# Paced start and an uneven split at the end of a graph-aggregation kernel

### What does this kernel compute?

```python
def reference(x, adj, W):          # x 8192x128, adj 8192x8192, W 128, all float32
    hidden = x * W
    y = x + adj @ hidden
    m = mean(y, axis=-1); v = var(y, axis=-1)
    return (y - m) / sqrt(v + 1e-5)
```

### What does the change do?

Paced tiles are now 36 and not 24: each is split by ScalarE in 4 pieces and by VectorE in 2 (4 in the first 4 tiles). In them TensorE takes, chunk by chunk, the high product, the x-low product and the low product of the chunk two before, over the tile's border. Loads and splits of x for the first group come two tiles earlier. ScalarE's queue issues the first two 256 KB loads of A, where it issued one. The last 5 tiles (before: 3) are done for 384 rows, then for 128 (before: 256 and 256); the first 384 rows are normalized by ScalarE with a bias, and the last 128 rows are stored by one transfer.

```diff
-HALVED = 20
+HALVED = 32
+LAG = 2
-LAST = 3
+LAST = 5
+SPLIT = 3
...
-    HALVES = [(GROUPS - 1, 0, BLOCKS // 2), (GROUPS - 1, BLOCKS // 2, BLOCKS)]
+    ENDS = [(GROUPS - 1, 0, SPLIT), (GROUPS - 1, SPLIT, BLOCKS)]
...
-                    elif (t, i) != (0, 0):
+                    elif t or i >= 2:
                         sp.dma_start(raw[:, t, i], head[t, i]).then_inc(landed, 16)
...
-                if g == 0:
-                    load_x(k)
+                if t == 0:
+                    load_x(0)
+                elif (t + 2) % FIRST == 0 and t + 2 < FIRST * TPG:
+                    load_x((t + 2) // FIRST)
                 load(t)
...
+            def first_rows(g, b0, b1):
+                act.wait_ge(shift_made, 1)
+                act.wait_ge(rstd_made, unit(g, b0) + 1)
+                act.wait_ge(rows_stored, 16 * g)
+                for b in range(b0, b1):
+                    act.activation(o_sb[:, b], z_of(g, b), ACT.Identity, bias=shift[:, b:b + 1],
+                                   scale=rstd[:, b:b + 1]).then_inc(rows_made, 1)
...
             act.dma_start(raw[:, 0, 0], head[0, 0]).then_inc(first_loaded[0][0], 16)
+            act.dma_start(raw[:, 0, 1], head[0, 1]).then_inc(first_loaded[0][1], 16)
...
-            for half in HALVES:
-                take_root(*half)
-            store(GROUPS - 1, BLOCKS - 1, BLOCKS)
+            first, second = ENDS
+            take_root(*first)
+            first_rows(*first)
+            take_root(*second)
+            store(*second)
...
+            def high_chunk(t, c):
+                ...
+                pe.wait_ge(hi_made, high_made(t, slice(c, c + 1)))
+                pe.matmul(sums[:, g % BANKS], x_hi[:, k, c * F:(c + 1) * F], hi_of(t, c), ...)
+            def rest_chunk(t, c):
+                ...
+                pe.matmul(sums[:, g % BANKS], x_lo[:, k, c * F:(c + 1) * F], hi_of(t, c), ...)
+            def low_chunk(t, c):
+                g, k = tile_at(t, TPG)
+                pe.wait_ge(lo_made, made(t, c * len(pieces(t)) // CHUNKS))
+                mm = pe.matmul(sums[:, g % BANKS], x_hi[:, k, c * F:(c + 1) * F], lo_of(t, c), ...)
+                if c == CHUNKS - 1:
+                    mm.then_inc(tile_used, 1)
+
+            def paced_products(t):
+                if t == 0:
+                    for c in range(CHUNKS):
+                        if c < len(WARM):
+                            zeros(WARM[c])
+                        high_chunk(t, c)
+                        if c >= LAG:
+                            low_chunk(t, c - LAG)
+                    for c in range(CHUNKS):
+                        rest_chunk(t, c)
+                else:
+                    for c in range(CHUNKS):
+                        high_chunk(t, c)
+                        rest_chunk(t, c)
+                        behind = t * CHUNKS + c - LAG
+                        low_chunk(behind // CHUNKS, behind % CHUNKS)
...
-            for t in range(TILES - LAST):
+            for t in range(PACED):
+                paced_products(t)
+            for c in range(CHUNKS - LAG, CHUNKS):
+                low_chunk(PACED - 1, c)
+            for t in range(PACED, TILES - LAST):
                 products(t)
...
             for t in range(TILES - LAST, TILES):
-                mm = last_products(t, *second[1:], between=first if t == TILES - LAST else None)
+                mm = last_products(t, *second[1:], between=first if t == TILES - LAST + 1 else None)
```

More of the change, by code:

```diff
@@ L85, in epilogue_of @@
         return [g for g in range(GROUPS - 1) if epilogue_from(g) + after == t]
+    PACED = FINE + HALVED
     def parts(n):
@@ L90, in pieces, with last_bank @@
     def pieces(t):
-        return parts(CHUNKS if t < FINE else 2 if t < FINE + HALVED else 1)
+        return parts(CHUNKS if t < FINE else 2 if t < PACED else 1)
     def high_pieces(t):
-        return parts(CHUNKS if t < FINE + HALVED else 1)
+        return parts(CHUNKS if t < PACED else 1)
     def made(t, i=None):
-        done = sum(len(pieces(u)) for u in range(min(t, FINE + HALVED))) + max(t - FINE - HALVED, 0)
+        done = sum(len(pieces(u)) for u in range(min(t, PACED))) + max(t - FINE - HALVED, 0)
         return done + (len(pieces(t)) if i is None else i + 1)
     def high_made(t, chunks):
-        done = sum(len(high_pieces(u)) for u in range(min(t, FINE + HALVED))) + max(t - FINE - HALVED, 0)
-        return done + (chunks.stop if t < FINE + HALVED else 1)
+        done = sum(len(high_pieces(u)) for u in range(min(t, PACED))) + max(t - FINE - HALVED, 0)
+        return done + (chunks.stop if t < PACED else 1)
     WHOLE = [(g, 0, BLOCKS) for g in range(GROUPS - 1)]
-    HALVES = [(GROUPS - 1, 0, BLOCKS // 2), (GROUPS - 1, BLOCKS // 2, BLOCKS)]
+    ENDS = [(GROUPS - 1, 0, SPLIT), (GROUPS - 1, SPLIT, BLOCKS)]
     def unit(g, b0):
         return g + (1 if b0 else 0)
-    def last_bank(h):
-        return (GROUPS + h) % BANKS
+    def last_bank(e):
+        return (GROUPS + e) % BANKS
     with ExitStack() as ctx:
@@ L145, in resnorm_program @@
         rstd = sb("rstd", [P, BLOCKS], align=32)
+        shift = sb("shift", [P, BLOCKS], align=32)
         eps = sb("eps", [P, 1], align=32)
@@ L149, in resnorm_program, with end_turned, z_of @@
         turned = ctx.enter_context(nc.psum_tensor("turned", [P, BLOCKS * F], F32))
-        def half_turned(h):
-            return turned if h == 0 else sums[:, last_bank(2)]
+        def end_turned(e):
+            return turned if e == 0 else sums[:, last_bank(2)]
+        def z_of(g, b):
+            bs = slice(b * F, (b + 1) * F)
+            return z[:, bs] if g < GROUPS - 1 else end_turned(b // SPLIT)[:, bs]
         consts_loaded = sem("consts_loaded")
@@ L169, in resnorm_program @@
         eps_made = sem("eps_made")
-        half_summed = sem("half_summed")
+        end_summed = sem("end_summed")
         first_made = sem("first_made")
-        half_joined = sem("half_joined")
+        end_joined = sem("end_joined")
         z_made = sem("z_made")
@@ L180, in resnorm_program @@
         rstd_made = sem("rstd_made")
+        shift_made = sem("shift_made")
         rows_made = sem("rows_made")
@@ L189, in piece_landed @@
                 return first_loaded[t][i], 16
-            if t < FINE + HALVED:
+            if t < PACED:
                 return half_loaded[t % RAW][i], 16 * (t // RAW + (0 if t % RAW < FINE else 1))
@@ L200, in lo_of @@
         def lo_of(t, chunks):
-            if t < TILES - 1:
+            if t < TILES - 2:
                 return a_lo[:, t % LO, chunks]
-            return x_lo[:, CHUNKS:2 * CHUNKS][:, chunks]
+            return (x_lo if t == TILES - 1 else x_hi)[:, CHUNKS:2 * CHUNKS][:, chunks]
         block = ctx.enter_context(nc.Block())
@@ L244, in _ @@
                     store(*WHOLE[done])
-            store(*HALVES[0])
-            store(GROUPS - 1, BLOCKS // 2, BLOCKS - 1)
-            sp.wait_ge(rows_stored, 16 * (GROUPS + 2))
+            store(*ENDS[0])
+            sp.wait_ge(rows_stored, 16 * (GROUPS + 1))
         @block.scalar
@@ L299, in _ @@
                 g, k = tile_at(t, TPG)
-                if g == 0 and k > 0:
-                    split_x(k)
                 split_tile(t)
+                if (t + 2) % FIRST == 0 and t + 2 < FIRST * TPG:
+                    split_x((t + 2) // FIRST)
                 for done in epilogue_of(t, COPY_AFTER):
@@ L322, in split_tile @@
             def split_tile(t):
-                if LO <= t < TILES - 1:
+                if LO <= t < TILES - 2:
                     vec.wait_ge(tile_used, t - LO + 1)
@@ L342, in join @@
                 h = unit(0, b0)
-                vec.wait_ge(half_summed, h + 1)
+                vec.wait_ge(end_summed, h + 1)
                 vec.wait_ge(first_made, 1)
@@ L346, in join @@
                                          scalar=w_sb[:, 0:1], in1=yT[:, b0 * P:b1 * P],
-                                         op0=ALU.mult, op1=ALU.add).then_inc(half_joined, 1)
+                                         op0=ALU.mult, op1=ALU.add).then_inc(end_joined, 1)
             def residual(g):
@@ L352, in residual @@
                 vec.wait_ge(z_made, g + 1)
-            def z_of(g, b):
-                bs = slice(b * F, (b + 1) * F)
-                return z[:, bs] if g < GROUPS - 1 else half_turned(b // (BLOCKS // 2))[:, bs]
             def statistics(g, b0, b1):
@@ L386, in refine, with shift_of @@
                    .then_inc(rstd_made, 1)
+            def shift_of(g, b0, b1):
+                vec.wait_ge(rstd_made, unit(g, b0) + 1)
+                vec.scalar_tensor_tensor(out=shift[:, b0:b1], in0=moments[:, b0:b1, 0], scalar=-1.0,
+                                         in1=rstd[:, b0:b1], op0=ALU.mult, op1=ALU.mult).then_inc(shift_made, 1)
             def rows(g, b0, b1):
@@ L409, in _ @@
                     rows(*WHOLE[done])
-            first, second = HALVES
+            first, second = ENDS
             first_part(GROUPS - 1)
@@ L416, in _ @@
```

(49 more changed lines are left out.)

### What does the profiler show before the change?

One profiled execution on the slowest core, in us unless ns is written; L12 is line 12 of the kernel. 1 busy time (PEld: TensorE's weight loads), 2 busy tenths in 40 slices (PEclk: granted clock), 3 DMA queues, 4 the chain that ended last, 5 costly groups with the idle time before them and its releaser, 6 DMA issues.

```text
span 719.6 us, 8315 instructions
## 1 busy us (share of the span) xinstructions
PE 711.6 (99%) x3182; PEld 587.0 (82%) x3182; DVE 646.6 (90%) x585; ACT 525.0 (73%) x379; POOL 41.5 (6%) x20
## 2 busy tenths in 40 slices
PE   8999999999999999999999999999999999999997
PEld 6788788888888888888888888888888888888886
DVE  5898798888888889999999999999999999998997
ACT  7898777777777777767777767777767776777772
POOL 0111111111112200000000000000000000000000
PEclk9999999999999999999999999999999999999999
DMA  9999999999999999999999999999999999999980
GB/s 322 417 419 422 425 426 425 422 425 425 428 411 395 401 387 389 365 388 406 368 393 404 374 383 392 374 411 393 359 420 382 378 404 393 375 399 386 403 330 15
DMA packets 46983, 277.70 MB, mean 386 GB/s; under 512 B 5344, under 2 KB 6112, under 8 KB 17248
## 3 DMA queue, kind: packets, MB, share of 16 engines
q1 hardware_dynamic: 46656, 276.85, 96.8%
q10 hardware_dynamic: 288, 0.33, 0.1%
HBM read 272.96 MB, written 4.19 MB: 385 GB/s over the span
## 4 chain that ended last, share of the span: by engine, by line
PE 89%; DMA 7%; DVE 2%; ACT 1%; issue 0%; SPq 0%; DVEq 0%; ACTq 0%
PE sums L448 29%; PE sums L443 29%; PE sums L456 29%; DMA raw<-adj_l 7%; DVE a_lo L329 2%; PE turned L514 1%; ACT a_hi L267 1%; DMA raw<-head_l 1%; PE sums L498 0%; PE sums L492 0%; PE sums L489 0%; DVE stats L361 0%; DVE yT L345 0%; PE sums L514 0%; SPq L214 0%
## 5 line engine op out<-in xcount | busy, mean ns | idle before, releaser
L329 DVE TENSOR_TENSOR a_lo<-raw,a_hi 128x2048 fp32r<-128x2048 f32 (+2 forms) x286 | 587.6, 2073 | 64.4 <-ACT a_hi L267 61.8
L267 ACT ACTIVATE a_hi<-raw 128x2048 fp32r<-128x2048 f32 (+1 forms) x326 | 498.0, 1540 | 170.4 <-PE sums L448 152.8
L443 PE MATMUL sums<-a_hi,x_hi 128*128 128x512 f32 x1012 | 275.5, 391 | 0.8 <-ACT a_hi L267 0.8
L448 PE MATMUL sums<-a_lo,x_hi 128*128 128x512 f32 x1012 | 273.1, 390 | 0.4 <-DVE a_lo L329 0.4
L456 PE MATMUL sums<-a_hi,x_lo 128*128 128x512 f32 x1012 | 270.7, 389 | 0.0
L448 PEld LDWEIGHTS sums<-a_lo,x_hi 128*128 128x128 f32 x1012 | 189.9, 188 | 41.6 <-DVE a_lo L329 2.2
L443 PEld LDWEIGHTS sums<-a_hi,x_hi 128*128 128x128 f32 x1012 | 188.8, 188 | 41.6 <-ACT a_hi L267 1.8
L456 PEld LDWEIGHTS sums<-a_hi,x_lo 128*128 128x128 f32 x1012 | 190.0, 188 | 39.7
L318 POOL TENSOR_TENSOR x_lo<-x_sb,x_hi 128x512 fp32r<-128x512 f32 x16 | 41.3, 2579 | 210.1 <-ACT x_hi L255 210.1
L285 ACT ACTIVATE root<-moments,eps 128x4 f32<-128x4 f32 (+1 forms) x17 | 5.1, 297 | 17.7 <-DVE moments L366 17.7
L393 DVE TENSOR_SCALAR o_sb<-z,moments,rstd 128x128 f32<-128x128 f32 x60 | 16.7, 341 | 0.0
(11 more groups left out here) (40 smaller groups left out, 45.9 us busy)
## 6 DMA issues: line engine op xcount, KB each, us to landing
raw<-adj_l SPq DMA_DIRECT2D x232, 1024.0 KB, 7.7
raw<-adj_l SPq DMA_DIRECT2D x40, 512.0 KB, 12.7
raw<-head_l SPq DMA_DIRECT2D x15, 256.0 KB, 5.6
x_sb<-x_l SPq DMA_DIRECT2D x15, 256.0 KB, 10.7
out_l<-o_sb SPq DMA_DIRECT2D x15, 256.0 KB, 8.0
raw<-head_l ACTq DMA_DIRECT2D x1, 256.0 KB, 3.0
xT_sb<-xT_l SPq DMA_DIRECT2D x1, 256.0 KB, 9.8
x_sb<-x_l SPq DMA_DIRECT2D x1, 192.0 KB, 3.0
```

The costliest lines, as they stand in the source:

```text
L267: act.activation(hi_of(t, cs), raw[:, t % RAW, cs], ACT.Copy).then_inc(hi_made, 1)
L329: vec.tensor_tensor(lo_of(t, cs), raw[:, t % RAW, cs], hi_of(t, cs).bitcast(F32), ALU.subtract).then_inc(lo_made, 1)
L443: pe.matmul(sums[:, bank], x_hi[:, k, c * F:(c + 1) * F], hi_of(t, c), start=(k == 0 and c == 0), stop=False)
L448: mm = pe.matmul(sums[:, bank], x_hi[:, k, c * F:(c + 1) * F], lo_of(t, c), start=False, stop=(t == final and c == CHUNKS - 1))
```

### How long did it take before?

| | |
|---|---|
| median of the runs | 721.37 us |
| profiled execution, its own time | 721.64 us |
| its span | 719.6 us |
| TensorE busy | 711.6 us (99%), 3182 matmuls |
| VectorE busy | 646.6 us (90%) |
| ScalarE busy | 525.0 us (73%) |
| DMA | 277.70 MB, 386 GB/s in the mean, 416 to 426 GB/s from 30 to 200 us |
| granted TensorE clock | 1.00 up to 700 us, 0.95 over the last 20 us |
| mean duration of a weight load | 188 ns in the 512-column products, 139 ns in the transposes |

### What happened to the run time?

New time over old: 1.0025, so close to no change.

The changed kernel takes 722.72 us (median of 14 runs, 722.29 to 724.03); the kernel before, run beside it, takes 721.09 us. The ratio is 1.0025, 95% interval [1.0017, 1.0032]: slower by 1.8 us, 1.2 to 2.3. It lies inside the stated range, but on the other side of "no change".

The account below looks back on a forecast made before the run. The prediction took TensorE to bound the kernel, idle only at the two ends. Start -2.8, end matmuls +3.5 and work after the last matmul -1.0 summed to -0.3 us, so 721.1 us, range 717.8 to 726.5.

Parts of the forecast that it names:

- stated range: Whole kernel: predicted time between 717.8 and 726.5 us, around 721.1 us.
- The matmuls of the end: Last five tiles: 384-column matmuls at 0.173 us and 128-column ones held by weight loads at about 0.12, +3.5 us.
- The steps behind the last product: After the last matmul: one block instead of two in join, transpose, statistics, aggregation and rows, about -1.0 us.
- The strongest way to end slower: Last tiles: 128-column fp32r matmuls cost as much as 512-column ones, about 0.21 us; kernel 726.7 us; no separate chance given.
- The start: First paced tiles: most of 1.9 us of stalls removed, up to 1 us more in the first tile, -2.8 us.
- The forecast of no change: Whole kernel: terms sum to -0.3 us, 721.1 us; chances faster by over 0.2% 0.41, within 0.2% 0.24, slower 0.35.

### Why was the prediction wrong?

The measured outcome is a slowdown of 0.25% (721.09 to 722.72 us), and its main cause is the uneven split of the last five tiles: in a run of fp32r products of 128 columns each takes 0.111 us, the pace of their 128x128 weight loads. By columns alone it would be 0.067 us, and 60 of them make 2.7 us of difference. With the end's sizes alone put back (last three tiles, 256 and 256 columns) the kernel took 720.59 us beside 720.93 for the kernel before, ratio 0.9993 [0.9984, 1.0002]. So the end costs 2.3 us, and the start gives back about 0.5 us by that ratio, which its interval does not tell from nothing.

- **The matmuls of the end: right.** The prediction took 0.12 us per 128-column matmul from the weight loads of the transposes and came to +3.5 us (read one load at a time, the same transposes already gave 0.11); the trace has 0.111, and the stretch from the 252nd tile to the end of the last product grew from 14.45 to 17.54 us, +3.09. That the limit does not lie in the columns was shown by a run with 192, 64 and 128 columns in the three products: loads of all three began 0.44 to 0.45 us per four. The Trainium skill, page "TensorE: Matmul & The Clock Gate", section "LDWEIGHTS (loading the stationary operand)", gives a weight load as its columns over 1.2 in ns; an estimate from it is 107 ns for 128 columns. With that rule this trace agrees, with 111 to 112 ns. The Trainium skill, the same page, section "Back-to-back issue gap", gives about 81 ns per matmul of 128 columns, and here the measurement decides for fp32r: 0.111 us.
- **The steps behind the last product: right.** One block in place of two was forecast to save about 1 us of 5.7; it saved 0.79 (5.73 to 4.94 us).
- **The strongest way to end slower: it did not happen.** It had 128-column matmuls costing as much as 512-column ones, put at 0.21 us (0.227 us here), and 726.7 us in all. At 0.111 us each they don't.
- **The start: the step that failed.** The prediction counted −2.8 us: 1.9 us of stalls between the second and the 26th tile, most of them to be removed, and up to 1 us more in the first tile. In the profiled pair the 37th tile begins 0.50 us earlier, and the medians with the end's sizes put back give 0.3 to 0.5 us. Six traces have the new start or a variant of it. "First tile" is how much earlier than before the second tile begins, with the low products still owed counted at 0.2267 us each; "stalls" is what TensorE then loses up to the 37th tile.

| run | second tile begins | first tile | stalls | 37th tile |
|---|---|---|---|---|
| kernel before | 10.25 us | | 1.91 us | 107.36 us |
| changed kernel | 10.27 | −0.47 | 0.94 | 106.86 |
| end's sizes put back | 9.25 | 0.55 | 1.17 | 106.07 |
| 192, 64 and 128 columns at the end | 9.36 | 0.44 | 1.36 | 106.37 |
| second piece on SyncE's queue | 9.55 | 0.25 | 1.39 | 106.59 |
| x two tiles later | 9.03 | 0.77 | 1.44 | 106.12 |
| low products three behind, end's sizes put back | 9.04 | 0.53 | 0.94 | 105.86 |

Three parts make up the gap between 2.8 us and 0.3 to 0.5:

- The stalls went only in part; this is the larger miss. Of 1.9 us, 0.9 to 1.4 were left. In the changed kernel 0.63 of its 0.94 us fall in the sixth tile: VectorE's subtraction took 1.87 us for 1.21 while GpSimd's x_lo ran beside it, and low products only two chunks behind feel that. With the low products three behind (and the end's sizes put back) this wait is gone and the kernel took 720.09 us, ratio 0.9986 [0.9977, 0.9995] to the kernel before. With x loaded and split two tiles later TensorE waited for x_lo instead, and the kernel took 722.48 us. Another 0.2 to 0.7 us went at the fifth tile in all runs but that one, where TensorE comes earlier than the data: the DMA engines are full from 4 us on (mean busy share 1.02 to 1.06 up to 22 us), so a lead won in the first tile is partly lost again there.
- First tile. In four of the five traces with two loads of A on ScalarE's queue it came out 0.44 to 0.77 us better, where up to 1 us was forecast. In the changed kernel's own trace it was 0.47 us worse, because the fourth piece was split only from 8.09 us and TensorE waited 1.41 us for it; the other four have 7.07, 7.18, 6.85 and 6.86 us. With the second piece on SyncE's queue again the kernel took 722.91 us, no better.
- The base. The profiled execution of before that showed 1.9 us of stalls took 721.64 us, 0.6 above the 721.0 us of the medians since. Some of those stalls may be of that one execution; there is one trace of it, so this was not tested. The run with the end's sizes put back was caught the other way, at 720.23 us for a median of 720.59; if both deviations lie in the start, its 1.29 us at the 37th tile shrink to about 0.4, which is what the medians give.

The forecast of no change rested on two terms of about equal size with opposite signs. The one read from rows of the same kind of work (weight loads, 128-column operations) held within 0.4 us; the one that took every stall of one trace as removable was off by 2.3.

What stays open: what delays the fourth piece in the changed kernel's profiled run, and why three executions with the same start reach the 37th tile up to 0.8 us apart.

### What carries over to other kernels?

Before a matmul is narrowed, compare its time by columns with its weight load: here 128 columns were less than a tenth cheaper than 256 (0.111 and 0.120 us), so splitting 512 into 384 and 128 costs 0.285 us per product where 256 and 256 cost 0.240 and the whole one 0.227. A shorter drain of 0.8 us does not pay for 60 such products. And a stall seen in the fill of a pipeline whose DMA is full is not yet a gain: ask what TensorE would wait for next, and take the stall from more than one execution. The same holds afterwards: one trace of the changed kernel puts the first tile 0.47 us behind, four others with the same loads of that tile put it 0.4 to 0.8 us ahead.

### What did the runs show of the hardware that was not expected?

- A run of 128x128 fp32r weight loads goes at 0.111 to 0.112 us each, the same before 64, 128 and 192 columns.
- VectorE's subtraction of 128x1024 took 1.83 to 1.87 us in place of 1.21 in five traces where it began while GpSimd's x_lo was running; in the changed kernel it overlapped it for 0.78 us and was 0.66 us longer, as if it had waited for the other to end. In all seven traces this subtraction ends 1.08 us after x_lo does, whether it began 0.34 us before that end or 0.78. It holds the other way round too: x_lo, which takes 1.28 to 1.38 us for the first tile, takes 1.82 to 1.86 when it begins inside a subtraction, and ends 1.15 to 1.16 us after it. The Trainium skill, page "SBUF — State Buffer", section "SBUF: two separate sides", says that a VectorE operation with two SBUF inputs and a GpSimd operation that reads SBUF exclude each other, and the later one fully blocks. With that rule the trace agrees, within 0.12 us.
- The same program's start differs from run to run: with identical first 36 tiles, the fourth piece's split began at 8.09, 7.07 and 7.18 us in three traces, and the 37th tile at 106.86, 106.07 and 106.37 us.
